# Attention unit by unit in another order, with joint transposes, joint outputs and a split weighted sum

## The diff under test

- A unit's row maxima lie in 32 columns for each of the four query tiles instead of 128, so that one 128x128 transpose turns all four; ScalarE copies the result into the queries in four pieces instead of one.
- Two units share the output bank: the values of even and odd units lie in different columns (0 to 7 and 16 to 23 of 32), and the copy, the transposes and the normalization are done once for two units. The rows of Wo are laid out to match.
- The weighted sum over the last keys is three float32r products of high and low parts instead of one float32 product. ScalarE takes the exponential a second time for the high part p_hi, GpSimd subtracts for the low part p_lo, and GpSimd splits the values.
- The second norm's four scalings go from VectorE to GpSimd, behind the inverse standard deviation.
- rank_rows has five matmuls instead of eight.
- The order of the instructions of PE, DVE and ACT is written out unit by unit; among other things all weighted sums of a unit stand together, and the first two scores of the next unit behind them.

```diff
-        mpad = sa("mpad", [P, 2, QT, P])
-        vx, vl = sa("vx", [P, NH, 32]), sa("vl", [P, NG, HG, 32])
+        mpad = sa("mpad", [P, 2, QT, 32])
+        vx, v_q = sa("vx", [P, NH, 32]), sa("v_q", [P, HG, DK])
+        vl_hi, vl_lo = sa("vl_hi", [P, NG, HG, 32], F32R), sa("vl_lo", [P, NG, HG, 32], F32R)
+        p_hi, p_lo = sa("p_hi", [P, S], F32R), sa("p_lo", [P, S], F32R)
...
 # GpSimd
+            def low_weights(b, m):
+
+                reach(pool, exp_done, b, 20, 5 * m + 1)
+                pool.tensor_tensor(p_lo[:, :], pf[:, 0, :], p_hi[:, :].bitcast(F32), ALU.subtract).then_inc(p_low_done, 1)
...
             def batch_inverse_std(b, nb):
                 reach(pool, ln_var, b, 1, nb + 3)
                 inverse_std(b + nb + 3, slice(0, QT))
+                reach(pool, ln_std, b, 1, nb + 3)
+                reach(pool, turned_lo, b, 1, nb)
+                reach(pool, copied, b, 1, nb)
+                for q in range(QT):
+                    row = xs[:, bass.ds((b + nb) * QT + q, 1), :].rearrange("p a d -> p (a d)")
+                    last = pool.tensor_scalar(xn_b[:, q, :], row, mv[:, q, 0:1], rstd[:, q:q + 1],
+                                              ALU.subtract, ALU.mult)
+                last.then_inc(normed, 1)
...
             def batch(b):
                 last = b == B - 1
                 for g in range(NG):
+                    low_weights(b, g)
...
 # ScalarE
             def q_max_rows(b, m):
                 reach(act, mt_mm, b, 4, m + 1)
-                act.activation(qs[96:128, m % 4, :], ps[96:128, M_, :], ACT.Copy).then_inc(qmax_done, 1)
+                for q in range(QT):
+                    last = act.activation(qs[96:128, m % 4, P * q:P * q + P], ps[32 * q:32 * q + 32, M_, 0:P], ACT.Copy)
+                last.then_inc(qmax_done, 1)
...
+                if t == 0:
+                    act.activation(p_hi[:, :], ps[:, ST_ + n % 2, :], ACT.Exp, scale=DK ** -0.5)
                 act.activation(pf[:, n % RP, :], ps[:, ST_ + n % 2, :], ACT.Exp, scale=DK ** -0.5).then_inc(exp_done, 1)
...
 # TensorE
             def turn_max(b, m):
...
-                for q in range(QT):
-                    last = pe.transpose(ps[:, M_, P * q:P * q + P], mpad[:, m % 2, q, :], ident)
-                last.then_inc(mt_mm, 1)
+                pe.transpose(ps[:, M_, 0:P], mpad[:, m % 2, :, :].rearrange("p q c -> p (q c)"), ident).then_inc(mt_mm, 1)
...
             def weighted(b, m, t):
                 n, g = 5 * m + t, m % 4
-                reach(pe, exp_done, b, 20, 5 * m + (1, 5, 5, 5, 5)[t])
                 if t == 0:
-                    reach(pe, os_done, b, 4, m)
+                    reach(pe, p_low_done, b, 4, m + 1)
+                else:
+                    reach(pe, exp_done, b, 20, 5 * m + 5)
+                if t == 0:
+                    if m % 2 == 0:
+                        reach(pe, os_done, b, 2, m // 2)
                     reach(pe, vx_done, b, 4, m + 1)
                     reach(pe, vl_done, b, 4, m + 1)
-                    last = pe.matmul(ps[:, O_, :], vl[:, g, :, :], pf[:, n % RP, :], start=True, stop=False,
-                                     skip_group_check=True)
+                    for i, (v, p) in enumerate(((vl_hi, p_hi), (vl_hi, p_lo), (vl_lo, p_hi))):
+                        last = pe.matmul(ps[:, O_, :], v[:, g, :, :], p[:, :], start=i == 0 and m % 2 == 0, stop=False,
+                                         skip_group_check=True)
...
             def rank_rows(b):
...
                 for t in range(QT):
-                    pe.matmul(ps[:, M_, QT * NE:QT * NE + NE], one_b[:, :], picks[:, t, :], start=t == 0, ...)
-                pe.matmul(ps[:, M_, 0:QT * NE], up_b[:, :], picks..., start=True, stop=True, ...)
-                for t in range(QT - 1):
-                    n = QT - 1 - t
-                    last = pe.matmul(ps[:, M_, NE * (t + 1):QT * NE]..., one_b[:, :], picks[:, t:t + 1, :]..., ...)
+                    pe.matmul(ps[:, M_, NE * (t + 1):QT * NE + NE]..., one_b[:, :], picks[:, t:t + 1, :]..., ...)
+                last = pe.matmul(ps[:, M_, 0:QT * NE], up_b[:, :], picks..., start=False, stop=True, ...)
...
 # TensorE, batch: the first unit of four
-                for g in range(NG):
-                    scores(b, g, 2)
-                    keys(b, g + 2)
-                    score_rows(b, g + 1, 1)
...
-                    turn_max(b, g + 1)
-                    weighted(b, g, 0)
...
-                    turn_out(b, g - 1)
-                    scores(b, g + 1, 0)
-                    scores(b, g + 1, 1)
-                    for t in range(1, 5):
-                        weighted(b, g, t)
-                    score_rows(b, g + 2, 0)
+                keys(b, 2)
+                score_rows(b, 1, 1)
+                scores(b, 0, 2)
+                if b >= 2:
+                    rank_rows(b - 2)
+                score_rows(b, 1, 2)
+                if b:
+                    turn_out(b, -1)
+                scores(b, 0, 3)
+                score_rows(b, 1, 3)
+                scores(b, 0, 4)
+                queries(b, 2)
+                turn_max(b, 1)
+                weighted(b, 0, 0)
+                for t in range(1, 5):
+                    weighted(b, 0, t)
+                scores(b, 1, 0)
+                score_rows(b, 2, 0)
+                scores(b, 1, 1)
```

More of the change, by code:

```diff
@@ L521, in low_block @@
                                   x_hi[:, c * S:(c + 1) * S].bitcast(F32), ALU.subtract).then_inc(xlo_done, 1)
-            low = 96 + HG
+            low = HG
             dve.memset(mpad[:, :, :, 0:low], 0.0)
@@ L526, in _ @@
                 dve.memset(mpad[:, i, :, low + SK - P:low + SK - P + 1], MASKED)
-            dve.memset(mpad[:, :, :, low + SK - P + 1:P], 0.0)
+            dve.memset(mpad[:, :, :, low + SK - P + 1:32], 0.0)
             for v, first in ((cum, 0), (nb, 1), (thr, P)):
@@ new lines, in batch @@
+                if b:
+                    value_rows(b, 0)
+                row_max(b, 1, 1)
+                key_stack(b, 2)
+                if b >= 2:
+                    slots(b - 2, 0)
+                    slots(b - 2, 1)
+                row_max(b, 1, 2)
+                row_max(b, 1, 3)
+                if b >= 2:
+                    slots(b - 2, 2)
+                if b == 0:
+                    block_statistics(2)
+                if b:
+                    normalize(b, -1)
+                q_stack(b, 2)
@@ new lines, in batch @@
+                if b >= 2:
+                    slots(b - 2, 3)
+                if b == 0:
+                    block_statistics(3).then_inc(ln_var, 1)
+                row_max(b, 2, 0)
+                if b == 0:
+                    scales(slice(QT, NT))
+                row_max(b, 2, 1)
+                key_stack(b, 3)
+                row_max(b, 2, 2)
+                row_max(b, 2, 3)
+                if b == 0:
+                    low_block(1)
+                q_stack(b, 3)
+                if b:
+                    add_attention(b, -1)
+                    batch_statistics(b, -1)
@@ new lines, in batch @@
+                row_max(b, 3, 0)
+                if b >= 2:
+                    gates(b - 2)
+                row_max(b, 3, 1)
+                if not last:
+                    key_stack(b, 4)
+                row_max(b, 3, 2)
+                normalize(b, 1)
+                row_max(b, 3, 3)
+                if not last:
+                    q_stack(b, 4)
+                if b == 0:
+                    low_block(2)
+                if b >= 2:
+                    slots(b - 2, 4)
+                if not last:
+                    row_max(b, 4, 0)
@@ new lines, in batch @@
+                if b >= 2:
+                    next_blocks(b - 2)
+                if b:
+                    batch_low(b, -1)
+                if not last:
+                    row_max(b, 4, 1)
+                if b:
+                    read_logits(b - 1)
+                if not last:
+                    key_stack(b, 5)
+                    row_max(b, 4, 2)
+                if b:
+                    pick(b - 1, 0)
+                if not last:
+                    row_max(b, 4, 3)
+                    q_stack(b, 5)
@@ L692, in _ @@
+                if b:
+                    pick(b - 1, 1)
+                    pick(b - 1, 2)
+                if b == 0:
+                    low_block(3)
+                if b:
+                    pick(b - 1, 3)
+                if not last:
+                    row_max(b, 5, 0)
             key_stack(0, 0)
@@ L743, in _ @@
             linear_half(2)
-            batch_norm(last, 0)
             next_blocks(last - 1)
@@ L944, in _ @@
             pool.wait_ge(ld_c, 32)
-            pool.memset(vx[:, :, DK:DK + 1], 1.0)
-            pool.tensor_copy(vl[:, :, :, DK:DK + 1], cst[:, C_QUAD:C_QUAD + HG].unsqueeze(1).unsqueeze(3).to_broadcast([P, NG, HG, 1])).then_inc(cleared, 1)
+            pairs = vx[:, :, :].rearrange("p (a u j) c -> p a u j c", u=2, j=HG)
```

(206 more changed lines are left out.)

87 lines of the change are left out of this document (42 added, 45 removed).

## The program it belongs to

```python
def xattn(Q, K, V, ..., attn_mask):
    q = (Q @ Wq.T + bq).reshape(Bq, Lq, 16, 8).transpose(0, 2, 1, 3)
    k = (K @ Wk.T + bk).reshape(Bq, Lk, 16, 8).transpose(0, 2, 1, 3)
    v = (V @ Wv.T + bv).reshape(Bq, Lk, 16, 8).transpose(0, 2, 1, 3)
    scores = einsum('bhqd,bhkd->bhqk', q, k) / sqrt(8)
    scores = where(mask == 0, -inf, scores)
    out = einsum('bhqk,bhkd->bhqd', softmax(scores), v)
    return out.transpose(0, 2, 1, 3).reshape(Bq, Lq, D) @ Wo.T + bo

x = x + xattn(layernorm(x), ctx_1024, ctx_1024, ..., mask)
x = x + ffn(layernorm(x), ...)   # top-2 of 16 experts, plus a shared expert
```

## The kernel as it stood

| | before |
|---|---|
| time, median of 3 runs | 283.51 us |
| span of the profiled execution | 281.9 us |
| TensorE matmul busy | 262.7 us (93%), 1753 instructions |
| VectorE busy | 205.0 us (73%), 725 instructions |
| ScalarE busy | 149.7 us (53%), 316 instructions |
| GpSimd busy | 147.6 us (52%), 244 instructions |
| chain that ended last, by engine | PE 75%, DVE 15%, ACT 3%, issue 3%, DMA 2%, POOL 1% |

### Its profile

The page is one execution under the profiler, slowest core; times in us unless marked ns, Lnnn a source line. Parts: engine busy times, 40 slices in busy tenths (PEclk is TensorE's granted clock), DMA queues, the critical chain, the costliest instruction groups (busy, mean ns, idle before and its releaser), DMA issues.

```text
span 281.9 us, 5905 instructions
## 1 busy us (share of the span) xinstructions
PE 262.7 (93%) x1753; PEld 199.6 (71%) x1753; DVE 205.0 (73%) x725; ACT 149.7 (53%) x316; POOL 147.6 (52%) x244
## 2 busy tenths in 40 slices
PE   7889899999899999899997998998799999999994
PEld 7755466566566565575554466797799999999984
DVE  2989565665867877878877798842487778877876
ACT  2536787665765575755665564311454555545430
POOL 3496725755344325448760567572066666666640
PEclk9999999999999999999999999999999999999998
DMA  5999980949895000001000011156739969595456
GB/s 194 391 356 395 404 353 5 100 49 105 212 393 194 0 3 0 0 3 38 30 12 0 30 51 38 38 144 192 232 80 282 298 181 316 147 288 194 128 192 213
DMA packets 28494, 44.25 MB, mean 157 GB/s; under 512 B 2752, under 2 KB 16064, under 8 KB 28464
## 3 DMA queue, kind: packets, MB, share of 16 engines
q1 hardware_dynamic: 21808, 36.57, 38.9%
q0 software_dynamic: 6656, 7.31, 12.0%
HBM read 27.05 MB, written 14.73 MB: 148 GB/s over the span
## 4 chain that ended last, share of the span: by engine, by line
PE 75%; DVE 15%; issue 3%; ACT 3%; DMA 2%; POOL 1%; DVEq 0%; ACTq 0%; POOLq 0%
PE ps L1516 8%; PE ps L1522 7%; PE ps L1533 7%; PE ps L1219 7%; PE ps L1247 6%; PE ps L1261 5%; PE ps L1257 4%; DVE mpad L600 4%; PE ps L1437 4%; PE ps L1217 4%; PE ps L1231 3%; PE ps L1163 3%; PE ps L1165 3%; PE ps L1164 3%; PE ps L1245 3%
## 5 line engine op out<-in xcount | busy, mean ns | idle before, releaser
L600 DVE TENSOR_REDUCE mpad<-ps 128x2 f32<-128x312 f32 x128 | 55.7, 476 | 23.7 <-PE ps L1219 23.2
L962 POOL DMA_INDIRECT result_rows<-yo,dest x47 | 45.1, 960 | 34.3 <-DVE yo L794 33.7
L835 POOL TENSOR_SCALAR ks<-k_stack,cst 128x160 fp32r<-128x160 f32 x64 | 30.0, 483 | 52.6 <-DVE k_stack L572 52.6
L1027 ACT ACTIVATE pf<-ps 128x512 f32<-128x512 f32 x80 | 46.3, 598 | 14.0 <-PE ps L1261 10.7
L889 POOL DMA_INDIRECT slot_rows<-xr,slot x32 | 31.4, 982 | 21.0 <-issue 20.4
L1219 PE MATMUL ps<-ks,qs 96*128 96x312 f32 x128 | 40.9, 381 | 0.7 <-DVE mpad L600 0.4
L1247 PE MATMUL ps<-qs,ks 128*128 128x512 f32 x64 | 32.9, 516 | 0.5 <-ACT pf L1027 0.5
L1148 ACT ACTIVATE e_s<-ps,wu 128x128 f32<-128x128 f32 x62 | 19.4, 364 | 21.9 <-PE ps L1516 21.9
L1533 PE MATMUL ps<-wd,e_h 128*128 (+1 forms) x188 | 28.6, 276 | 0.6 <-DVE yo L794 0.6
L1219 PEld LDWEIGHTS ps<-ks,qs 96*128 96x128 f32 x128 | 24.1, 194 | 5.5 <-issue 2.9
L1533 PEld LDWEIGHTS ps<-wd,e_h 128*128 128x128 f32 x188 | 24.7, 192 | 0.8 <-issue 0.8
(11 more groups left out here) (198 smaller groups left out, 603.7 us busy)
## 6 DMA issues: line engine op xcount, KB each, us to landing
wu<-w_biased SPq DMA_DIRECT2D x31, 322.0 KB, 4.5
wr<-w_up SPq DMA_DIRECT2D x1, 5152.0 KB, 25.6
w_biased<-wr SPq DMA_DIRECT2D x1, 5152.0 KB, 16.7
slot_rows<-zero SPq DMA_DIRECT2D x1, 3120.0 KB, 27.9
xg<-slot_rows SPq DMA_DIRECT2D x12, 260.0 KB, 4.1
wd<-w_down SPq DMA_DIRECT2D x1, 2048.0 KB, 12.0
xo<-result_rows SPq DMA_DIRECT2D x3, 512.0 KB, 5.7
xs<-bor POOLq DMA_DIRECT2D x1, 1024.0 KB, 11.3
```

The lines of the kernel that those rows point to most:

```text
L600: dve.tensor_reduce(mpad[:, m % 2, step // 2 * 2 + i, 96 + 2 * a:98 + 2 * a], ps[:, KS_ + i, 0:2 * SKM].rearrange("p (c k) -> p c k", c=2) ...
L835: pool.tensor_scalar(ks[:, HG * (m % 4) + j, :], k_stack[:, m % 2, :], cst[:, C_SELM + j:C_SELM + j + 1], cst[:, C_SELO + j:C_SELO + j + 1 ...
L962: pool.indirect_dma_start(out=result_dram[:, :], out_offset=bass.IndirectOffsetOnAxis(ap=dest[:, n:n + 1], axis=0), in_=yo[:, n % RO, :], ...
L1027: act.activation(pf[:, n % RP, :], ps[:, ST_ + n % 2, :], ACT.Exp, scale=DK ** -0.5).then_inc(exp_done, 1)
```

## A guess before measuring

TensorE was taken to bound attention, busy 40.81 of 42 us. From 283.5 us, 12 were subtracted (11.7 over 16 units, perhaps 0.3 from rank_rows) and 3 added for waits: 274.5 us, range 270 to 281.

## On the chip

Change in run time: +2.6%.

The changed kernel took 291.14 us (median of 4 runs, 290.31 to 291.88) against 283.54 us for the kernel before on the same chip: a ratio of 1.026 with a 95% interval of 1.022 to 1.030. It is slower, and the profiled span went from 281.9 to 289.5 us. The ratios in this document leave out the runs of a kernel that lie over 1.5% above its fastest one, while the medians given beside them count all runs.

A forecast was written before the change was run, and what follows sets the result against it.

The forecast's parts named there:

- TensorE sets the pace, and each unit sheds about 0.73 us: Four batches of attention: TensorE, busy 40.81 of 42 us, bounds the time; 0.73 us per unit saves 11.7 over 16 units.
- the joint transposes, joint outputs and the new order, 0.57 of the forecast: Each unit on TensorE: one transpose of the maxima instead of four saves 0.37 us, output transposes every second unit 0.2.
- 0.16 were forecast: Sum over the last keys, each unit: three float32r products take 0.70 us instead of 0.86 for the float32 sum.
- GpSimd's 20 us of subtractions fit "at its load": Low part of the weights: about 1.28 us per unit on GpSimd, 20 in all, fits, with the unit's other work between.
- GpSimd's norm costs perhaps half a microsecond in the tail: In the tail GpSimd's norm comes before its sends, costing perhaps half a microsecond; VectorE is freed but off the path.
- 0.2 us per unit, 3 us in all, are enough for the new waits: Attention units: waits from longer chains, such as the copied maxima and GpSimd's low part, charged 0.2 us per unit, 3 us.
- the copied maxima in four pieces would be the strongest danger (0.9 us per unit): Every unit waits 0.9 us for copied maxima, exponentials or GpSimd's low part: 14.4 us lost, 286 us; chance of slower 0.10.
- the new order itself is harmless: No separate charge for the new order; in-order engines meeting it badly was the strongest contrary case, 286 us; slower 0.10.

## Looking back

### Why the prediction was wrong

The forecast was 274.5 us (270 to 281) and faster; 291.14 us was measured, 7.6 us slower than before. **The main cause: the change gave GpSimd two pieces of work that TensorE waits for, the subtraction that makes the low part of the split weights and the four scalings of the second norm. GpSimd runs them in order behind its other work, its scatter transfers among it, and is the fullest engine after TensorE from 107 to 149 us (busy for 33.06 of 42 us). The two longest waits for it took 3.10 and 3.11 us, and behind them TensorE's granted clock fell to half for 6.5 and 10 us.** With the split alone undone (the subtraction, the second exponential and the splitting of the values) the kernel took 278.55 us, with the norm alone put back on VectorE 284.82, and with the norm back and the transfers later (and three more products of zeros early on) 279.09, all against 291.14.

- *That TensorE sets the pace, and each unit sheds about 0.73 us.* Right, where nothing disturbs it: from the fourth unit to the fourteenth the granted clock never falls, and there the changed kernel took 83.57 us instead of 90.51 for ten units, 0.69 less per unit. The parts were not all as forecast, though. With one float32 product instead of the three, the same ten units took 81.15 us, 0.94 per unit below before. So the joint transposes, joint outputs and the new order, 0.57 of the forecast, are worth more than that; the split saved 0.17 us of TensorE's time per unit (0.90 instead of 1.07 us from the transpose of the maxima to the next sums), where 0.16 were forecast, and cost 0.24 on balance.
- *That GpSimd's 20 us of subtractions fit "at its load", since other work of the unit lies between them and their use.* This is the step that failed. A load averaged over 42 us (24.14 busy) hides that GpSimd issues four to eight scatter transfers in a row, one every 1.26 us, and that an engine in order can't put an urgent 1.27 us subtraction ahead of them. TensorE waited 4.4 us in all for the low part, 3.10 of it behind four transfers. When those transfers were moved, a wait of 3.14 us appeared behind them in their new place, and the kernel took 287.92 us. In four units without transfers and at the full clock TensorE was idle for 2.5 us with the split and for 0.2 without it; 0.5 of that were waits for the low part itself. How the split delays the rest, VectorE's stacked queries above all, is not shown.
- *That GpSimd's norm costs perhaps half a microsecond in the tail.* Also failed: a term taken from no row. Four scalings take 3.12 us on GpSimd and 1.32 on VectorE, and they stand on the path: TensorE waited 3.11 us for them after the last batch, and 5.1 in all. The Trainium skill, "GPSIMD Engine Reference" (section 3, Performance versus the Vector engine), has GpSimd about twice as slow as VectorE in an elementwise operation with two input tensors; the trace agrees for the subtraction (1.27 us against 0.68 for one of the same size on VectorE). The scaling, which has one input tensor, took 2.4 times as long.
- *That 0.2 us per unit, 3 us in all, are enough for the new waits.* The waits were added up at their own length. The trace shows more: TensorE idle for about 3 us, and then 6.5 us and 10 us at a granted clock of 0.50. Filling the three longest waits with products of zeros, and changing nothing else, took the kernel to 284.30 us, 6.8 us less, though a new wait took part of it back. Not every wait is followed by a fall. The same instructions with the same wait of 0.74 us near 20 us were followed by the half clock in two profiles (the changed kernel and the one with the transfers moved) and not in two others (the norm moved back, and the waits filled); and a wait of 2.68 us in the first batch, followed by the half clock in the changed kernel, left the clock at 1.00 with the norm back and the transfers later. So a part of a run's loss, about 1.7 us for the stretch near 20 us, looks like chance, in the 6.8 us too. The Trainium skill, "TensorE: Matmul & The Clock Gate" (Part 1: The HAM clock gate), names the two levels 1.2 and 2.4 GHz and says that idling leads to the lower one; the windows agree, with 1.00 and 0.50 inside the stretches.
- *That the copied maxima in four pieces would be the strongest danger (0.9 us per unit).* Mis-aimed: the copies take 1.07 us (four times 0.267) as estimated, but the list of TensorE's waits shows them once, with 0.7 us. The forecast named GpSimd's low part and the exponentials in the same breath, in every unit alike; it was the low part, and most of it in one place, behind the transfers.
- *That the new order itself is harmless.* Nearly: with the norm back on VectorE and the transfers later the kernel beats the one before by 4.5 us. In the first batch a wait of 2.7 us for the statistics of later blocks stays, and when the scales were moved it became one of 2.4 us for the normalized rows. Of the 3.65 us that the changed kernel lost up to the fourth unit, about 2.7 are the clock's: in two profiles without a slow stretch there (the norm back and the transfers later; the waits filled) it took 44.62 and 44.67 us instead of 47.29. The last microsecond, and the gain that should have stood there, were not recovered by any run.

### What to carry to other kernels

Before work goes to an engine that "has room", look at what stands ahead of it in that engine's queue at the moment it is needed, not at the mean load; here a 1.27 us subtraction cost 3.1 us of waiting because four 1.26 us transfers stood ahead. Price a moved operation by a row of the engine it moves to. Count a wait of TensorE together with what the granted clock shows behind it; in this kernel useless products in the three longest waits brought up to 6.8 us. And look at several runs before a slow stretch is put down to an edit: some come and go between profiles of the same instructions.

### What the runs showed of the hardware that was not expected

A small VectorE operation with two tensors as inputs (128x12, the scales) takes 0.17 us in the kernel before and in the one without the split. In the changed kernel it takes 1.22 us, and ends with GpSimd's subtraction, which began 0.06 us earlier. VectorE's and GpSimd's timelines of the changed kernel:

```profile
32.39 1.22 DVE L384 SCALAR_TENSOR_TENSOR nmr<-mv,rstd 128x12 f32<-128x12 f32 x1 [1.85 <-POOL rstd L905]
...
32.33 1.26 POOL L892 TENSOR_TENSOR p_lo<-pf,p_hi 128x512 fp32r<-128x512 f32 x1
```

Four of the experiments show the same pair with 1.22 or 1.23 us; with the scales moved behind the subtraction's end it took 0.22. The Trainium skill, "GPSIMD Engine Reference" (section 1, Specifications), says that the two engines share their ways into the on-chip memory and that VectorE operations with two inputs there can collide with GpSimd; the trace shows here that the small one lasted as long as the large one. TensorE feels it in the first batch: its wait behind these scales is 2.68 us in the changed kernel and 1.62 with the split alone undone, 1.06 less, about what the small operation lost. How much of the time that the other units lose comes from this was not measured.
